# A slot for each hand-over in hops 1 to 5, incoming rows added on VectorE, and f32 0/1 matrices in memory

## The edit

Each hand-over from one engine to the next gets a lag of its own in hops 1 to 5, so the list of slots is 16 deep, not 8, and the dense and edge jobs are mixed evenly. The incoming row is added on VectorE for D1, D2, P2, P4 and P5 (`residual`), not on TensorE. In hops 2 and 4 the nodes' own rows are summed by extra matmuls, not by a VectorE add. The evictions of D1 move from VectorE to ScalarE, and so do the turned rows of D2. The 0/1 matrices are stored and loaded as f32, and `widen` goes. The normalization of layer 0, D1 and P2 becomes four instructions, with a bias row added in each. The final normalization of the nodes without edges becomes a job of its own, DO, that loads its row a second time; 38 of the 98 move into hop 5. Several rings get more buffers.

```diff
...
@@ -111,28 +114,40 @@
 GROUP_AT = tuple(sum(GROUPS[:g]) for g in range(len(GROUPS) + 1))
 RG = 24
 GT = MR * max(GROUPS)
-D2_SPLIT, D3_SPLIT = 49, 28
+D2_SPLIT, D3_SPLIT, OUT_SPLIT = 49, 28, 60
+SCATTER_LAG = 28
+OWN_SUMS = (2, 4)
+DEPTH, AHEAD_OF_POST = 16, 9
 D_F, D_INDEX, D_WT, D_VCOL, D_R, D_LAST = 4, 6, 7, 8, 9, 10
 PE_LAST = 9
-XIN, OWN, XST, GST, S8, G4 = 5, 4, 3, 3, 4, 2
-NX, NH, NYR = 5, 3, 3
+XIN, OWN, XST, GST, SEL, G4 = 10, 4, 4, 3, 3, 2
+NX, NH, NYR, NOUT = 5, 3, 6, 4
 EDGE_KINDS = tuple(f"P{k}" for k in range(1, 6))
 
-T_LAG = {"D1": 2, "D2": 2, "D3": 2, **{p: 2 for p in EDGE_KINDS}}
-H_LAG = {"D1": 3, "D2": 3, "P1": 3, "P3": 3}
-Y_LAG = {kind: 4 for kind in T_LAG}
-E_LAG = {"D1": 5, "D2": 5, "D3": 5, "P1": 5, "P3": 5}
-Z_LAG = {"D1": 5, "D2": 5}
-A_LAG = {"D3": 4}
-Q_LAG = {kind: 5 for kind in ("D1", "D2", "D3", "P2", "P4", "P5")}
-R_LAG = {kind: 6 for kind in Q_LAG}
-X_STORE_LAG = {kind: 7 for kind in ("D1", "D2", "D3", "P2", "P4")}
-G_STORE_LAG = {kind: 6 for kind in E_LAG}
-SD_LAG = {"P1": 5, "P2": 7, "P3": 5}
+HIDDEN = ("D1", "D2", "P1", "P3")
+T_LAG = {kind: 2 for kind in ("D1", "D2", "D3") + EDGE_KINDS}
+X_LAG = {kind: 3 for kind in T_LAG}
+H_LAG = {kind: 4 for kind in HIDDEN}
+F_LAG = {kind: 5 for kind in HIDDEN}
+Y_LAG = {kind: 6 if kind in HIDDEN else 4 for kind in T_LAG}
+E_LAG = {kind: Y_LAG[kind] + 1 for kind in HIDDEN + ("D3",)}
+A_LAG = {"D1": E_LAG["D1"] + 1, "D2": E_LAG["D2"] + 1, "DO": 2, **{p: Y_LAG[p] + 1 for p in ("P2", "P4", "P5")}}
+Q_LAG = {kind: lag + 1 for kind, lag in A_LAG.items()}
+R_LAG = {kind: lag + 2 for kind, lag in A_LAG.items()}
+L_LAG = {kind: lag + 3 for kind, lag in A_LAG.items()}
+N_LAG = {kind: lag + 4 for kind, lag in A_LAG.items()}
+X_STORE_LAG = {kind: N_LAG[kind] + 1 for kind in ("D1", "D2", "DO", "P2", "P4")}
+G_STORE_LAG = {kind: lag + 1 for kind, lag in E_LAG.items()}
+SD_LAG = {"P1": E_LAG["P1"] + 1, "P2": N_LAG["P2"] + 1, "P3": E_LAG["P3"] + 1}
+T2_LAG, X2_LAG, Y2_LAG, E4_LAG, G4_STORE_LAG = ({"P4": N_LAG["P4"] + i} for i in range(1, 6))
+C_LAG = {kind: 1 for kind in EDGE_KINDS}
+GROUP_LAG = dict(edges=1, scores=2, maxima=3, exp=4, totals=5, ln=6, logs=7, exp2=8, weights=9, columns=10)
+LAGS = dict(c=C_LAG, c0=C_LAG, c1=C_LAG, sf=C_LAG, t=T_LAG, ht=X_LAG, x=X_LAG, xd=X_LAG, h=H_LAG, g=F_LAG, y=Y_LAG,
+            e=E_LAG, ed=E_LAG, aw=A_LAG, q=Q_LAG, r=R_LAG, l1=L_LAG, l=L_LAG, n=N_LAG, sd=SD_LAG, t2=T2_LAG, x2=X2_LAG,
+            y2=Y2_LAG, e4=E4_LAG, gd={}, ga={}, gp={})
...
-DVE_XT = ("D1", "D2", "D3")
-DVE_E = ("D1",)
+DVE_XT = ("D1", "D3")
...
+def mixed_evenly(a, b):
+
+    out, at = [], 0
+    for n, job in enumerate(a):
+        upto = len(b) * (n + 1) // len(a)
+        out += b[at:upto] + [job]
+        at = upto
+    return out + list(b[at:])
+
+
 def window_jobs(k, dense, ahead=0):
 
     out, carried, at = [], [], 0
-    spans = [GROUPS[g] for g in range(len(GROUPS) - 2)] + [0, 0]
+    spans = [GROUPS[g] for g in range(len(GROUPS) - 2)] + [5, 5]
     spans[0] += ahead
+    if k == 5:
+        spans = [1, 1] + [0] * (len(GROUPS) - 2)
     for g, size in enumerate(GROUPS):
         upto = round(len(dense) * sum(spans[:g + 1]) / sum(spans))
-        between = in_blocks(carried, dense[at:upto])
+        between = (in_blocks if k == 5 else mixed_evenly)(carried, dense[at:upto])
         at = upto
-        after = between[-4:]
-        out += between[:len(between) - len(after)] + [("G", g)] + after + [("-", 0)] * (4 - len(after))
+        after = between[-AHEAD_OF_POST:]
+        out += between[:len(between) - len(after)] + [("G", g)] + after + [("-", 0)] * (AHEAD_OF_POST - len(after))
         carried = [(f"P{k}", c) for c in range(GROUP_AT[g], GROUP_AT[g + 1])]
...
     nodes = list(range(NODE_MACROS))
     dense = {1: [("D1", c) for c in nodes],
              2: [("D2", c) for c in nodes[:D2_SPLIT]],
-             3: [("D2", c) for c in nodes[D2_SPLIT:]] + [("D3", c) for c in nodes[:D3_SPLIT]],
-             4: [("D3", c) for c in nodes[D3_SPLIT:]], 5: []}
+             3: [("D2", c) for c in nodes[D2_SPLIT:]] + [(kind, c) for c in nodes[:D3_SPLIT] for kind in ("D3", "DO")],
+             4: [(kind, c) for c in nodes[D3_SPLIT:OUT_SPLIT] for kind in ("D3", "DO")]
+             + [("D3", c) for c in nodes[OUT_SPLIT:]],
+             5: [("DO", c) for c in nodes[OUT_SPLIT:]]}
...
@@ -709,11 +744,11 @@
                     if j == first_post:
                         sp.wait_ge(fix_store, 16 * fix_stores[k - 1])
                         if k == 1:
-                            stored(sp, W0, "s8out")
-                    emptied(sp, name, "s8in", j)
-                    s = plan.slot(name, "s8in", j)
-                    sp.dma_start(sel8[:, s, :, :], sel8_d[c, :, :].rearrange("p (u i) -> p u i", u=MR)
-                                 ).then_inc(R["s8in"][s], 16)
+                            stored(sp, W0, "sel_out")
+                    emptied(sp, name, "sel_in", j)
+                    s = plan.slot(name, "sel_in", j)
+                    sp.dma_start(sel[:, s, :, :], sel_d[c, :, :].rearrange("p (u i) -> p u i", u=MR)
+                                 ).then_inc(R["sel_in"][s], 16)
                     if k < 5:
...
                 def scatter(c):
                     j = posts[c]
                     s = plan.slot(name, "out", j)
+                    if c == 0:
+                        settle_kind(pool, name, "n", "DO")
+                        stored(pool, name, "xst")
                     wait(pool, S["n"], plan.seen(name, "n", j))
                     for u in range(MR):
                         nc.gpsimd.indirect_dma_start(out=out, out_offset=at_row(scat_i, MR * c + u),
-                                                     in_=xrows(s, P)[:, u, :], in_offset=None,
+                                                     in_=outs[:, s, u, :], in_offset=None,
                                                      bounds_check=NODES - 1, oob_is_err=False
                                                      ).then_inc(R["out"][s], 16)
...
@@ -1042,11 +1084,15 @@
                     bank = psT[:, buf(name, "psT", j, "T"), :]
                     freed(pe, name, "psT", j, "T")
                     if kind in EDGE_KINDS:
-                        wait(pe, S["c"], plan.seen(name, "c", j))
-                        wait(pe, S["sf"], plan.seen(name, "sf", j))
+                        chosen = sel[:, plan.slot(name, "sel_in", j), :, :]
+                        for step in ("c0", "c1") if k in OWN_SUMS else ("c",):
+                            wait(pe, S[step], plan.seen(name, step, j))
+                        filled(pe, name, "sel_in", j)
                         for u in range(MR):
-                            last = mm(bank[:, P * u:P * u + P], gat[:, gm(c) + u, 0:P], sel[:, buf(name, "sel", j), u, :],
-                                      start=True, stop=True)
+                            o = bank[:, P * u:P * u + P]
...
                         for u in range(MR):
                             for half in range(nh):
                                 o, a = yrow(bank, u), hidden[:, half, P * u:P * u + P]
-                                if kind in ("D1", "D2"):
-                                    last = mm(o, a, W2R[layer[kind]][:, half, :], start=half == 0 and u % 2 == 0,
-                                              stop=half == nh - 1, skip_group_check=True)
-                                else:
...
                     else:
                         fold, wide = (R1, ROW) if kind == "P2" else (cen, P)
                         turned_out(j)
-                        filled(pe, name, "xin", j)
-                        own_rows = rows132(plan.slot(name, "xin", j))
                         for u in range(MR):
-                            o = yrow(bank, u, wide)
-                            mm(o, turnedx[:, P * u:P * u + P], fold[:, 0:wide], start=True, stop=False)
-                            last = mm(o, ident[:], own_rows[:, u, 0:wide], start=False, stop=True)
+                            last = mm(yrow(bank, u, wide), turnedx[:, P * u:P * u + P], fold[:, 0:wide], start=True,
+                                      stop=True)
                     last.then_inc(S["y"], 1)
-
-                def residual(j):
-                    kind, c = jobs[j]
-                    bank = psY[buf(name, "psY", j)]
-                    res, wide = (R1, ROW) if kind == "D1" else (cen, P)
-                    step = "ed" if kind in DVE_E else "e"
-                    wait(pe, S[step], plan.seen(name, step, j))
-                    for u in range(MR):
-                        last = mm(yrow(bank, u, hi=wide), xT[:, buf(name, "xT", j), P * u:P * u + P], res[:],
-                                  start=False, stop=True, skip_group_check=True)
-                    last.then_inc(S["z"], 1)
 
...
                 def product5(j):
-                    freed(pe, name, "psH4", j)
                     wait(pe, S["x2"], plan.seen(name, "x2", j))
```

(176 more changed lines are left out.)

261 lines of the change are left out of this document (128 added, 133 removed).

## What the kernel has to compute

```python
def _gat_layer(x, src, dst, W, a_src, a_dst, b, n):      # layers 1 and 2, two rounds, relu between
    h = x @ W
    e = leaky_relu((h @ a_src)[src] + (h @ a_dst)[dst], 0.2)
    w = jnp.exp(e - segment_max(e, dst, n)[dst])
    alpha = w / segment_sum(w, dst, n)[dst]
    return segment_sum(alpha[:, None] * h[src], dst, n) + b

x = _layernorm(x + _L0_gnn_ref(x, edge_attr_128, src, dst, ...))   # gather-sum, then a two-layer MLP
x = _layernorm(x + _L1_gnn_ref(x, edge_index, ...))                # hops 1 and 2, hidden width 256
x = _layernorm(x + _L2_gnn_ref(x, edge_index, ...))                # hops 3 and 4, hidden width 128
x = _layernorm(x + _L3_gnn_ref(x, edge_index, ...))                # hop 5, four heads
```

## The kernel as it stood

| what | before |
|---|---|
| median of 3 runs | 3640.15 us (3639.1 to 3647.22) |
| profiled execution: time / span | 3644.34 us / 3642.5 us |
| busy TensorE | 2676.3 us (73%) |
| busy VectorE | 2037.5 us (56%) |
| busy ScalarE | 1658.5 us (46%) |
| busy GpSimd | 2009.3 us (55%) |
| DMA | 614.48 MB, mean 169 GB/s |

### Its profile

How to read it: one execution, slowest core, us unless ns; L and a number is a source line. 1 busy time by engine, 2 the same in 40 slices (tenths; PEclk the granted TensorE clock), 3 DMA queues, 4 the chain that set the end, 5 groups by cost and what they waited for, 6 DMA issues and landing times.

```text
span 3642.5 us, 53865 instructions
## 1 busy us (share of the span) xinstructions
PE 2676.3 (73%) x17150; PEld 2220.4 (61%) x17150; DVE 2037.5 (56%) x3760; ACT 1658.5 (46%) x4088; POOL 2009.3 (55%) x1992
## 2 busy tenths in 40 slices
PE   0899998799996999588876887764676665254554
PEld 0777777678885777366665666644566664244444
DVE  2676766555554555366675566866666654332344
ACT  0455555445553666255553566643544442122222
POOL 4577777777777760376402755107633001777774
PEclk9999999899998999799997999987988887566676
DMA  4677777585555664278763877847776652333221
GB/s 42 180 204 207 206 198 178 136 150 168 169 168 156 194 186 134 80 245 257 235 204 117 252 239 240 265 128 240 248 221 224 202 175 77 73 79 80 77 80 34
DMA packets 430021, 614.48 MB, mean 169 GB/s; under 512 B 114418, under 2 KB 178900, under 8 KB 429742
## 3 DMA queue, kind: packets, MB, share of 16 engines
q1 hardware_dynamic: 366254, 508.15, 44.9%
q0 software_dynamic: 63488, 102.89, 13.0%
HBM read 333.10 MB, written 281.22 MB: 169 GB/s over the span
## 4 chain that ended last, share of the span: by engine, by line
PE 27%; POOL 25%; DVE 17%; issue 15%; ACT 9%; DMA 3%; SPq 3%; DVEq 0%; POOLq 0%; ACTq 0%
POOL gat L897 9%; POOL src_row L880 5%; POOL out L907 5%; PE psH L1066 4%; PE psT L1048 3%; PE psY L1108 3%; PE psY L1097 3%; DVE ss L1805 3%; POOL node_map L802 3%; PE psY L1085 2%; PE psY L1098 2%; POOL own L828 2%; DVE xst L1825 2%; ACT sq L1414 2%; POOL gat L821 2%
## 5 line engine op out<-in xcount | busy, mean ns | idle before, releaser
L897 POOL DMA_INDIRECT gat<-table_g,src_row x588 | 600.2, 1021 | 354.2 <-issue 174.9
L1805 DVE TENSOR_REDUCE ss<-sq 128x4 f32<-128x512 f32 x441 | 300.8, 682 | 485.4 <-ACT sq L1414 483.0
L897 POOL DMA_INDIRECT gat<-table_x,src_row x392 | 406.4, 1037 | 197.6 <-issue 116.4
L1066 PE MATMUL psH<-xT,w 128*128 128x512 f32 x882 | 437.9, 606 | 0.3
L1420 ACT ACTIVATE lnv<-ss,bcol 128x4 f32<-128x4 f32 x441 | 131.1, 297 | 648.6 <-DVE ss L1805 648.6
L1478 ACT ACTIVATE hT<-psH,bcol 128x512 f32<-128x512 f32 x441 | 301.9, 687 | 216.1 <-PE psH L1066 200.5
L1048 PE MATMUL psT<-sel,gat 128*128 128x128 f32 x1960 | 299.3, 302 | 133.7 <-DVE gat L1847 77.6
L1097 PE MATMUL psY<-cen,xT 128*128 128x128 f32 x784 | 211.7, 363 | 226.0 <-DVE xst L1825 226.0
L1825 DVE TENSOR_TENSOR xst<-psY,rstd 128x512 f32<-128x512 f32 (+1 forms) x343 | 237.0, 691 | 239.7 <-DMA out<-xst,scat_i 223.7
L1048 PEld LDWEIGHTS psT<-sel,gat 128*128 128x128 f32 x1960 | 269.4, 213 | 160.9 <-issue 93.9
L1097 PEld LDWEIGHTS psY<-cen,xT 128*128 128x128 f32 x784 | 167.5, 264 | 240.8 <-DVE xst L1825 240.4
(11 more groups left out here) (355 smaller groups left out, 6029.5 us busy)
## 6 DMA issues: line engine op xcount, KB each, us to landing
table_x<-xst SPq DMA_DIRECT2D x441, 264.0 KB
xin<-table_x SPq DMA_DIRECT2D x441, 264.0 KB
table_g<-gst SPq DMA_DIRECT2D x392, 264.0 KB
own<-table_x SPq DMA_DIRECT2D x98, 264.0 KB, 3.7
own<-table_g SPq DMA_DIRECT2D x98, 264.0 KB, 4.5
xin<-in_x SPq DMA_DIRECT2D x97, 256.0 KB
out<-xst SPq DMA_DIRECT2D x97, 256.0 KB
sel<-sel_d SPq DMA_DIRECT2D x245, 64.0 KB
```

Of the source, the lines that this page charges most:

```text
L897: nc.gpsimd.indirect_dma_start(out=gat[:, gm(c) + u, :], out_offset=None, in_=table[GATHER[k]], in_offset=at_row(src_row, MR * c + u)).the ...
L1066: mm(psH[:, buf(name, "psH", j, "", half), :], W1[layer[kind]][:, half, :], xT[:, buf(name, "xT", j), :], start=True, stop=True).then_inc( ...
L1805: vec.tensor_reduce(ss[:, buf(name, "ss", j), :, :], sq[:, buf(name, "sq", j), :, :], AX.X, ALU.add).then_inc(S["r"], 1)
```

## On the chip

Run time went down by 5.2%.

| what | before | after |
|---|---|---|
| median | 3643.68 us (4 runs, 3639.1 to 3650.09) | 3458.19 us (4 runs, 3446.34 to 3461.19) |
| ratio after / before | | 0.9484, 95% interval 0.9455 to 0.9513 |
| span of the profiled execution | 3642.5 us | 3444.5 us |
| busy TensorE, VectorE | 2676.3, 2037.5 us | 2379.3, 2166.2 us |
| DMA | 614.48 MB | 698.61 MB |

What follows compares the result with a forecast made beforehand. Hops 2 to 4 were taken as bound by no engine but by in-order hand-overs, hop 1's first part by TensorE, the gain limited by traffic. The terms summed to -260 us, giving 3380 us, 3220 to 3550 in 8 of 10 cases.

Steps and rivals of the forecast that it cites:

- the terms of W0 and hop 2: W0: +15 us for the four-part normalization and wider stores; hop 2: -70 us, mostly from hand-overs in slots of their own.
- The term of hop 4: Hop 4: -110 us, of 223 us in which TensorE is idle; 38 final normalizations also leave the hop.
- The term of hop 1: Hop 1: -60 us, of 104 us; GpSimd's index look-up holds part of it back.
- The term of hop 5: Hop 5: only -5 us, since its GpSimd indirect transfers stay.
- The term of hop 3: Hop 3: -30 us; already moving 227 GB/s at a DMA share of 0.72, it can shrink little.
- The rival: Extra bytes saturate DMA queues, hop ends drain longer; hops 2 to 4 gain nothing, W0 pays: about 3690 us; slower: 0.08.

## Looking back

### Why the forecast had the direction and most of the size

The forecast was 3380 us against 3640 before: hop 1 -60, hop 2 -70, hop 3 -30, hop 4 -110, hop 5 -5, W0 +15. Measured were 3458 us, 185.5 us less than before. One profiled execution of each kernel, 198 us apart, gives W0 about +12 us, hop 1 +4, hop 2 -66, hop 3 -16, hop 4 -162 and hop 5 +30. So the terms of W0 and hop 2 were right, and the total owes something to luck: hop 4 gave 52 us more than its term, while hop 1 fell short by 64 us, hop 5 by 35 and hop 3 by 14.

**The main cause.** The gain rests on giving each hand-over between engines a slot of its own. With the row jobs' hand-overs put back into shared slots and the rest of the change kept, the kernel took 3929 us: 471 us more than the change, and 280 more than the kernel before. So nothing else in the change gives the gain without them. Every engine walks over its steps in order, so a wait for a step of the same slot holds up all the later work behind it. In hop 4 VectorE waited 156 us for ScalarE's squares before and 13 us after; the forecast had named this wait.

The 471 us are not what own slots are worth to the kernel before. The residual add on VectorE brings a hand-over to ScalarE's squares that the kernel before didn't have, and on shared slots ScalarE waited 148 us for it in hop 2 alone. That own slots would be enough by themselves is not shown: no run gave them to the kernel before and nothing else.

**What stands beside it.** The parts don't add up, since they work through each other. Putting the removed matmuls back onto TensorE cost 77 us (3535 us). Keeping the 38 last normalizations in hop 4, out of hop 5, cost 54 us (3512 us). Going back to dense and edge jobs in blocks, on own slots, cost 65 us (3523 us). The even mixing alone, put into the old kernel, made it 147 us slower (3796 us): here, the job order that alternates kinds pays only where hand-overs have slots of their own. What the f32 matrices without `widen`, the moved evictions, the own rows as matmuls and the longer rings are worth one by one was not tried.

**The term of hop 4 was too small.** Forecast -110, measured -162 us. The 38 normalizations that leave the hop were inside that term without a price of their own. In the run that keeps them there the hop took 556 us, against 636 before and 474 in the change. VectorE had as much work in it as before (375 against 377 us) and waited 17 us for the squares. So 80 us of the 162 went with VectorE's work still in the hop, and 82 come with the moved jobs.

**The term of hop 1 failed.** Forecast -60, measured +4 us. TensorE did lose work, 719 to 628 us busy in the hop, but what went came back as waiting. TensorE ran through its dense jobs early and then waited 128 us, 29 before, for the gathers of the first edge group, which stand behind GpSimd's look-up of the row indices (196 transfers). The look-up's last transfer started at 1082 us before and at 1091 after. The forecast named the look-up and let it hold back only part of the saving. The change also put 77 of the 98 dense jobs ahead of that group, where the kernel before had 80, so three more fall into the edge part, in which TensorE is busy 96% of the time. With 96 dense jobs ahead of the group, the wait fell by 62 us but hop 1 by only 30, since the edge part then lacked dense work to fill TensorE (87% busy). That test gave back about half of the missing gain and left 67 us of the wait; what a shorter look-up would give is not shown.

**The term of hop 5 failed.** Forecast -5, measured +30 us. The hop is paced by GpSimd: 196 gathers and 196 scatters, 0.3 us apart. The gathers' mean went from 977 to 1166 ns, 37 us in all. Taking the 38 normalizations out of the hop gave 27 us back and a mean of 1031 ns. The forecast held that these transfers "stay", and missed that the jobs that move into the hop lengthen them. These jobs bring VectorE work and DMA traffic together, and no run separates the two.

**The term of hop 3 and the traffic.** Forecast -30, measured -16 us. The forecast said that the added bytes limit what hops 2 to 4 can gain, hop 3 most. The trace bears out the place: in the middle of hops 2 to 4 the DMA engines' share was 0.98 to 1.00 at 335 to 345 GB/s, where the means before were 0.67, 0.72 and 0.63. TensorE was busy 40 to 43 of each 50 us in these stretches too, and putting its removed work back cost hop 3 17 us, so that the bytes are what binds there is not shown. The rival, a full DMA queue that leaves nothing to gain in hops 2 to 4, was right that it fills up and wrong that nothing is left. That fewer bytes would shorten these hops was not tried.

### What to carry to other kernels

Where engines walk in order over a shared list of steps, count a hand-over and its answer within one step as a wait of every engine in it, and move the answer to the next step before taking work off any engine; then look again at the order of jobs, since one that loses on shared steps can win on separate ones, as here. Price relief of a busy engine only up to the next thing that the stretch waits for, and test whether the freed time has work to fill it. When work moves under a stretch that GpSimd's indirect transfers pace, count what it does to each of them.

### What the runs showed of the hardware that was not expected

In this trace GpSimd's gathers were slow where VectorE was busy, more than where the DMA engines were. Two stretches of 50 us of the change, the first with the DMA engines full in hop 4, the second at the start of hop 5:

```profile
2500.00:2550.00 50.00, 40.29 (x300) 38.91 (x301) 33.97 (x59) 25.61 (x82) 38.71 (x38) 0.90 1.00 335
2920.00:2970.00 50.00, 1.70 (x9) 0.94 (x9) 49.90 (x92) 29.04 (x79) 41.47 (x29) 0.50 0.92 303
```

With VectorE busy 34 of 50 us and a DMA share of 1.00 a gather took 1.04 us; with VectorE busy 49.9 us and a share of 0.92 it took 1.46 us, by the groups of the two stretches:

```profile
L931 POOL DMA_INDIRECT gat<-table_g,src_row x38 | 39.6, 1043 | 11.6 <-issue 11.6
```

```profile
L931 POOL DMA_INDIRECT gat<-table_g,src_row x29 | 42.3, 1457 | 8.8 <-issue 8.8
```

Between them lies a stretch of hop 2 (1730 to 1780 us): VectorE busy 46.5 of 50 us, a share of 1.00, 1.28 us a gather. In hop 5's stretch VectorE did mostly reductions, adds and scalings, the last two with both inputs from on-chip memory. The Trainium skill ("SBUF — State Buffer", section "Who interferes with whom") says that a VectorE instruction with two inputs in that memory contends with a GpSimd instruction that reads it. The same section of the Trainium skill infers that VectorE's adds and scalings of this kind (`tensor_tensor`) leave alone the interface through which a DMA's descriptors are written. So the section fits the 1.46 us only if issuing a gather also reads that memory, and no run here shows that. This is a correlation within one trace: no run took VectorE's adds away alone.
